# Eight batches written out one after another, with plain numbers in the waits, and a shorter last batch

## The edit

The five `Fori` loops become Python loops, so that each engine's program holds the eight batches one after another, and every wait and address is a constant. In batch 7 all engines leave out what served a next batch: loads, statistics and normalisation of the next input, the `g` units, `next_v_part`, the first keys and queries and two score tiles. The counts of later semaphore targets in that batch are lowered accordingly. The products of batch 7 itself and their order stay.

```diff
-            with pe.Fori(0, B) as b:
+            for b in range(B):
+                last_batch = b == B - 1
                 ...
-                    if fill_of(u) is not None:
+                    if fill_of(u) is not None and not (last_batch and fill_of(u)[0] == "g"):
                         fill(b, u)
                 ...
-                pe.wait_ge(wv_in, b * 16 + 32)
-                pe.wait_ge(next_lo, b * KT + KT)
-                xs, wv = (nhi, nlo), split_place(wv_place[:])
-                next_v_part(next_v(b, 0), 0, range(KT), xs, wv)
+                if not last_batch:
+                    pe.wait_ge(wv_in, b * 16 + 32)
+                    pe.wait_ge(next_lo, b * KT + KT)
+                    xs, wv = (nhi, nlo), split_place(wv_place[:])
+                    next_v_part(next_v(b, 0), 0, range(KT), xs, wv)
                 for p in (PAIRS - 2, PAIRS - 1):
                     for j in range(2):
                         last_projection(b, 1, j, p)
-                next_v_part(next_v(b, 1), 2, range(KT), xs, wv)
+                if not last_batch:
+                    next_v_part(next_v(b, 1), 2, range(KT), xs, wv)
                 gn_matmul(b, GN_OWN, 0)
-                next_v_part(next_v(b, 2), 4, range(1), xs, wv)
+                if not last_batch:
+                    next_v_part(next_v(b, 2), 4, range(1), xs, wv)
                 gn_matmul(b, GN_OWN, 1)
-                next_v_part(next_v(b, 2), 4, range(1, KT), xs, wv, take=False)
-                next_v_part(next_v(b, 3), 6, range(KT), xs, wv)
+                if not last_batch:
+                    next_v_part(next_v(b, 2), 4, range(1, KT), xs, wv, take=False)
+                    next_v_part(next_v(b, 3), 6, range(KT), xs, wv)
                 ...
                 pv1(1, 2, ms=first)
-                pe.wait_ge(wqk_in, b * (16 * PAIRS) + 96)
-                channel_unit(s_unit(b, S_K0), wqk, P, rests(b, GN_AGAIN))
-                channel_unit(s_unit(b, S_Q0), wqk, 0)
+                if not last_batch:
+                    pe.wait_ge(wqk_in, b * (16 * PAIRS) + 96)
+                    channel_unit(s_unit(b, S_K0), wqk, P, rests(b, GN_AGAIN))
+                    channel_unit(s_unit(b, S_Q0), wqk, 0)
                 pv1(1, 2, ms=second)
                 pv1(1, 3, ms=first)
-                scores0(b, 0, 1)
-                scores0(b, 1, 1)
+                if not last_batch:
+                    scores0(b, 0, 1)
+                    scores0(b, 1, 1)
                 pv1(1, 3, ms=second)
```

More of the change, by code:

```diff
@@ L257, in s_unit @@
         def s_unit(b, u):
-            return u % 2, b * (S_BATCH // 2) + (PRO // 2 + u // 2)
+            left_out = [S_NV] + [S_LAST1 + 2 + n for n in range(MT // 2 - 1)] if b == B - 1 else []
+            return u % 2, b * (S_BATCH // 2) + (PRO // 2 + u // 2) - sum(n < u and n % 2 == u % 2 for n in left_out)
         def pro_unit(u):
@@ L280, in post, with norm @@
         def post(b, u):
-            return bank(b, u % 2, BANK_POST[u % 2] + u // 2)
+            left_out = 2 * (b == B - 1 and u % 2 == 1)
+            return bank(b, u % 2, BANK_POST[u % 2] + u // 2 - left_out)
+        def norm(b, which):
+            return b * 2 + which - (b == B - 1 and which == GN_OWN)
         def gn_banks(b, which):
@@ L294, in applied @@
         def applied(b, which):
-            return 0 if which == GN_FIRST else b * A_BATCH + A_PRO + (which - 1) * KT
+            left_out = KT * (b == B - 1 and which == GN_OWN)
+            return 0 if which == GN_FIRST else b * A_BATCH + A_PRO + (which - 1) * KT - left_out
         def rests(b, which):
@@ L418, in _ @@
             sp.wait_ge(w_out, W_OUT)
-            with sp.Fori(0, B) as b:
-                following = sp.snap((b + 1) % B)
-                following_x = x[bass.ds(following, 1)].rearrange("b p k n -> (b p) k n")
+            for b in range(B):
+                last_batch = b == B - 1
                 sp.wait_ge(y_out, b * (16 * KT * NH) + 16)
-                sp.dma_start(y[:], x[bass.ds(b, 1)].rearrange("b p k n -> (b p) k n")).then_inc(y_in, 16)
+                sp.dma_start(y[:], x[b]).then_inc(y_in, 16)
                 for p in range(PAIRS):
@@ L434, in _ @@
                             sp.dma_start(wqkf, WQK_D[p + 2]).then_inc(wqk_in, 16)
-                        else:
-                            sp.dma_start(xa[:], following_x).then_inc(x_in, 16)
+                        elif not last_batch:
+                            sp.dma_start(xa[:], x[b + 1]).then_inc(x_in, 16)
                     for g in range(1, 4 if p < PAIRS - 1 else 3):
@@ L446, in _ @@
                 sp.wait_ge(o_ready[k], n + 1)
-                sp.dma_start(wv_place[:].bitcast(F32), WV_D).then_inc(wv_in, 16)
+                if not last_batch:
+                    sp.dma_start(wv_place[:].bitcast(F32), WV_D).then_inc(wv_in, 16)
                 inverse_in(b * R_BATCH + GROUPS0 - 1, 1)
@@ L452, in _ @@
                 sp.dma_start(pt[:, 2 * KT * C:].bitcast(F32), M2_D).then_inc(m_in, 16)
[L455 to L461, removed]
+                if not last_batch:
+                    proj = s_unit(b, S_LAST1 + 1)
+                    sp.wait_ge(s_ready[proj[0]], proj[1] + 1)
+                    for p in range(2):
+                        sp.dma_start(wpf[p], WP_D[p]).then_inc(wp_in, 16)
+                    unit = next_v(b, MT // 2 - 1)
+                    sp.wait_ge(s_ready[unit[0]], unit[1] + 1)
+                    sp.dma_start(wqkf, WQK_D[0]).then_inc(wqk_in, 16)
                 spread_inverse(b * R_BATCH + GROUPS0, 0)
@@ L464, in _ @@
                     store(b, 0, c)
-                unit = s_unit(b, S_S1 + MT - 1)
-                sp.wait_ge(s_ready[unit[0]], unit[1] + 1)
-                sp.dma_start(xb[:], following_x).then_inc(x_in, 16)
+                if not last_batch:
+                    unit = s_unit(b, S_S1 + MT - 1)
+                    sp.wait_ge(s_ready[unit[0]], unit[1] + 1)
+                    sp.dma_start(xb[:], x[b + 1]).then_inc(x_in, 16)
                 spread_inverse(b * R_BATCH + GROUPS0 + 1, 1)
@@ L470, in _ @@
                 store(b, 1, 1)
-                next_first(s_unit(b, S_K0), s_unit(b, S_Q0))
+                if not last_batch:
+                    next_first(s_unit(b, S_K0), s_unit(b, S_Q0))
                 store(b, 1, 2)
@@ L474, in _ @@
             sp.wait_ge(y_out, 16 + 16 * B * KT * NH)
[L475 to L479, removed]
         @block.tensor
@@ L531, in gn_matmul @@
                     pe.wait_ge(o_free[k], n)
-                pe.wait_ge(gn_stat, b * (2 * (KT + 1)) + which * (KT + 1) + KT + i)
+                pe.wait_ge(gn_stat, norm(b, which) * (KT + 1) + KT + i)
                 src = mv[:, :, 0] if i == 0 else gs[:, 1, :]
@@ L869, in _ @@
             exp(1, 1, att(0, 1), None)
-            with act.Fori(0, B) as b:
+            for b in range(B):
+                last_batch = b == B - 1
                 m, tn = b * M_BATCH, b * T_BATCH
@@ L879, in _ @@
                         exp(u + 2, m + u + 2, att(b, u + 2), tn + u + 1)
-                    if 0 <= u - U_COEF - 2 < KT:
+                    if 0 <= u - U_COEF - 2 < KT and not last_batch:
                         next_hi(b, u - U_COEF - 2)
@@ L887, in _ @@
                 nc.scalar.activation(o_of[1][0][own[1], cols], osum[own[1], :], ACT.Identity, bias=0.0).then_inc(o3_hi, 1)
-                next_v_out(next_v(b, 0), 0)
-                next_v_out(next_v(b, 1), 1)
-                act.wait_ge(gn_coef, b * 2 + (GN_OWN + 1))
+                if not last_batch:
+                    next_v_out(next_v(b, 0), 0)
+                    next_v_out(next_v(b, 1), 1)
+                act.wait_ge(gn_coef, norm(b, GN_OWN) + 1)
                 group_norm(y, GN_OWN)
-                next_v_out(next_v(b, 2), 2)
-                next_v_out(next_v(b, 3), 3)
+                if not last_batch:
+                    next_v_out(next_v(b, 2), 2)
+                    next_v_out(next_v(b, 3), 3)
                 for c in range(KT):
@@ L912, in _ @@
                         exp(i + 2, m + i + 2, s_unit(b, first + i + 2), tn + i + 1)
[L913 to L918, removed]
+                if not last_batch:
+                    act.wait_ge(x_in, b * 32 + 48)
+                    group_norm(xb, GN_NEXT)
+                    qk_hi(s_unit(b, S_K0), 2, BK0, 0)
+                    qk_hi(s_unit(b, S_Q0), 0, BQ0, 0)
+                    for u in range(2):
+                        exp(u, b * M_BATCH + M_BATCH + u, s_unit(b, S_BATCH + u), None)
         @block.vector
@@ L980, in gn_mean @@
             def gn_mean(b, which):
-                dve.wait_ge(gn_step, b * (2 * GN_STEPS) + (which * GN_STEPS + NH * KT))
+                dve.wait_ge(gn_step, norm(b, which) * GN_STEPS + NH * KT)
                 op.memset(spare[:, 6:7], 0.0)
@@ L986, in gn_deviation @@
             def gn_deviation(b, which):
-                step0 = b * (2 * GN_STEPS) + (which * GN_STEPS + NH * KT)
```

(43 more changed lines are left out.)

## What the kernel has to compute

```python
x_norm = group_norm(x, gamma, beta)                       # layer 0, 8 heads
q, k, v = split(einsum('bchw,oc->bohw', x_norm, w_qkv) + b_qkv)
attn = softmax(einsum('bhcn,bhcm->bhnm', q, k) * hd ** -0.5)
x = x + proj(einsum('bhnm,bhcm->bhcn', attn, v))
hn = group_norm(x, gn_gamma, gn_beta)                     # layer 1, 1 head
q, k, v = conv1x1(hn, q_w, q_b), conv1x1(hn, k_w, k_b), conv1x1(hn, v_w, v_b)
attn = softmax(einsum('bci,bcj->bij', q, k) * c ** -0.5)
x = x + conv1x1(einsum('bcj,bij->bci', v, attn), proj_w, proj_b)
```

## The kernel as it stood

| | |
|---|---|
| median of three runs | 3549.59 us |
| profiled execution, its own time | 3545.42 us |
| its span | 3543.6 us |
| TensorE busy | 3441.8 us, 97% |
| VectorE, ScalarE, GpSimd busy | 57%, 43%, 18% |
| 665 to 1090 us, about one batch in the middle | TensorE busy 414.43 us of 425.00, granted clock 1.00 |
| 3335 to 3385 us, last projection to second norm of batch 7 | TensorE busy 45.85 us of 50.00, granted clock 0.97 |
| 3385 to 3490 us, layer 1 of batch 7 | TensorE busy 105.00 us of 105.00, granted clock 1.00 |
| instructions fetched by the two instruction queues | 2.51 and 0.92 MB, for 49,134 instructions |

### Profiler output for the unedited kernel

The page is one execution under the profiler, slowest core; times in us unless marked ns, Lnnn a source line. Parts: engine busy times, 40 slices in busy tenths (PEclk is TensorE's granted clock), DMA queues, the critical chain, the costliest instruction groups (busy, mean ns, idle before and its releaser), DMA issues.

```text
span 3543.6 us, 49134 instructions
## 1 busy us (share of the span) xinstructions
PE 3441.8 (97%) x17380; PEld 2566.8 (72%) x17380; DVE 2029.7 (57%) x2894; ACT 1522.2 (43%) x2369; POOL 622.1 (18%) x416
## 2 busy tenths in 40 slices
PE   8999999999999999999999999999999999999999
PEld 6666886668866687666876678766786668866688
DVE  4576356763567535674366833667346673467634
ACT  1554226542265423653146622566125552255422
POOL 0124001230022300232002310024001240012400
PEclk8999999999999999999999999999999999999999
DMA  9122023230322303222032220322213230132302
GB/s 334 45 75 96 25 75 84 66 105 12 102 66 66 107 7 111 55 66 104 12 120 49 60 101 24 112 57 56 94 42 96 76 91 37 54 97 72 105 15 78
DMA packets 95049, 270.25 MB, mean 76 GB/s; under 512 B 28608, under 2 KB 39104, under 8 KB 83904
## 3 DMA queue, kind: packets, MB, share of 16 engines
q1 hardware_dynamic: 94784, 266.83, 24.2%
HBM read 200.43 MB, written 29.66 MB: 65 GB/s over the span
## 4 chain that ended last, share of the span: by engine, by line
PE 79%; issue 8%; DVE 7%; ACT 3%; DMA 2%; DVEq 0%; ACTq 0%; SPq 0%
PE ops L508 16%; PE sps L545 13%; PE ops L604 11%; PE tps L591 10%; PE sps L581 10%; PE sps L508 7%; PE sps L522 5%; PE tps L508 4%; DVE nmax L1063 3%; DMA rb<-inverse_sums 2%; PE sps L644 1%; DVE p_odd L1069 1%; PE sps L495 1%; ACT otmp L823 1%; ACT pr L800 1%
## 5 line engine op out<-in xcount | busy, mean ns | idle before, releaser
L800 ACT ACTIVATE pr<-sps,nmax 128x1024 f32<-128x1024 f32 x578 | 645.5, 1117 | 706.4 <-DVE nmax L1063 403.4
L1063 DVE TENSOR_REDUCE nmax<-sps 128x1 f32<-128x1024 f32 x514 | 625.4, 1218 | 130.7 <-PE sps L581 103.7
L591 PE MATMUL tps<-idn,pr 128*128 128x128 f32 x4608 | 614.1, 274 | 41.3 <-DVE p_odd L1069 33.0
L591 PEld LDWEIGHTS tps<-idn,pr 128*128 128x128 f32 x4608 | 533.8, 140 | 143.3 <-DVE p_odd L1069 44.1
L1320 POOL TENSOR_TENSOR kq<-osum,rb 64x512 fp32r<-64x512 f32 x64 | 98.3, 1536 | 1985.6 <-DVE osum L1093 1983.8
L508 PE MATMUL sps<-kq,xn 128*128 128x512 f32 x1536 | 362.8, 393 | 0.0
L508 PEld LDWEIGHTS sps<-kq,xn 128*128 128x128 f32 x1536 | 284.8, 188 | 57.3
L508 PE MATMUL ops<-xn,wqk 128*128 128x512 f32 x1152 | 292.1, 400 | 10.5 <-DVE kb L1040 10.5
L581 PE MATMUL sps<-kb,qb 128*128 128x512 f32 x1024 | 293.1, 408 | 0.0
L581 PE MATMUL sps<-kq 128*128 128x512 f32 x1032 | 287.3, 401 | 3.8 <-issue 1.7
L508 PE MATMUL ops<-pt,v 128*128 128x256 f32 (+1 forms) x1536 | 271.3, 337 | 0.0
(11 more groups left out here) (128 smaller groups left out, 4189.4 us busy)
## 6 DMA issues: line engine op xcount, KB each, us to landing
rb<-inverse_sums SPq DMA_DIRECT2D x144, 256.0 KB, 3.7
wqk<-wqk_split SPq DMA_DIRECT2D x33, 1024.0 KB, 4.8
pt<-m_split SPq DMA_DIRECT2D x16, 2048.0 KB, 10.0
kq<-kq SPq DMA_DIRECT2D x68, 256.0 KB, 4.0
y<-in_x SPq DMA_DIRECT2D x8, 2048.0 KB, 7.7
kb<-kb SPq DMA_DIRECT2D x64, 256.0 KB, 4.0
wp<-wp_split SPq DMA_DIRECT2D x32, 512.0 KB, 4.4
xa<-in_x SPq DMA_DIRECT2D x8, 2048.0 KB, 7.8
```

Of the source, the lines that this page charges most:

```text
L591: last = nc.tensor.transpose(tps[h][:, j * P:(j + 1) * P], pr[:, i % 2, (4 * h + j) * P:(4 * h + j + 1) * P], idn[:])
L800: nc.scalar.activation(pr[:, i % 2, :], sps[unit[0]][:], ACT.Exp, bias=nmax[:, i % 4:i % 4 + 1], accum_out=rsum[:, i // GRP % 2, i % GRP:i ...
L1063: op.tensor_reduce(out=nmax[:, i % 4:i % 4 + 1], in_=src[:], axis=AX.X, op=ALU.max, negate=True).then_inc(maxed, 1)
```

## A guess before measuring

TensorE was taken to bound the kernel, busy 414 of 425 us in a middle batch. Savings of 12.7 + 10 + 2 + 16 + 12, about 53 us, from 3549.6 gave 3497 us; predicted 3498 us, range 3476 to 3522 us.

## Measured

The edit saved 1.2% of the run time.

The changed kernel takes 3505.64 us (median of four runs, 3502.21 to 3507.22) against 3548.99 us: 43 us less, a ratio of 0.9878 with a 95% interval of 0.9861 to 0.9895. A second set of runs gave 3503.92 us against 3545.40 us, 0.9888 (0.9871 to 0.9904). The forecast was 3498 us.

What follows compares the result with a forecast made beforehand.

Steps and rivals of the forecast that it cites:

- plain numbers in waits: Waits inside all eight batches: constants shorten VectorE's gaps; of roughly 8 us a batch TensorE waits, 1.5 us go, 12 us in all.
- The end of batch 7: 48 matmuls for next keys and queries (10.9 us) and 8 for scores (1.8 us) go in full, 12.7 us.
- The next batch's values: Batch 7: dropping 96 matmuls, 22 us or more but partly filler during the second norm, gains about 10 us.
- the idle TensorE that was foretold: Second norm of batch 7: without the values' matmuls as filler, 10 us stay as idle TensorE.
- The slow start after it: After the second norm's idle time in batch 7: another slow start of TensorE, costing 1.9 us.
- The slow start of the projection: Batch 7: without the first 24 values matmuls before it, the projection pays their slow start, 1.9 us.
- The last pair of heads without the next norm's work: Batch 7: the lighter last pair of heads may give 2 us.
- The boundary: Where batches meet: VectorE loses 3.3 us, taken for branch and registers; writing out gives some 2 us at eight places, 16 us.
- The way to a slower time: Long straight programs fetched less smoothly starve engines by 10 us per batch: 80 us against 25 us cut, 3605 us; slower 0.03.

## Review

### Why the forecast held, and which of its terms did not

The change gained 43 us, 3549.0 to 3505.6 (41 us in a second set of runs), where 53 us were forecast. Its main cause is the last batch: with the cut alone, and loops kept for the first seven batches, the kernel took 3520.4 us against 3546.0, 25.6 us less. The rest comes from the written-out programs: with those alone and nothing cut it took 3534.4 us, 11.6 us less. Set against each other stretch by stretch, the profiled executions give 24.1 us for the work cut from batch 7, 13.5 us for the seven steps from one batch to the next and 9.3 us for TensorE's clock in batches 1 to 6, less 2.8 us lost in the prologue (nothing in a second profile) and 3.2 us in batch 0.

The two runs add up to 37 us, and both of them hold the step into batch 7, 2.1 us. That the change itself gave 41 to 43 us was not traced to a step; TensorE's clock moves about as much between executions, some 5 us in the prologue and up to 9 us in the batches.

That the time came within 8 us of the forecast of 3498 us is in part luck: 12 us that were guessed for plain numbers in waits did not come, and 9 us that the forecast did not have, from TensorE's clock, did.

The end of batch 7, forecast at 12.7 us: right. The 48 matmuls for the next keys and queries and the 8 for its scores stood in an unbroken TensorE stream; that end is 12.63 us shorter.

The next batch's values, forecast at 10 us out of 22: right in sum, 9.2 us. They had covered the second norm, and the idle TensorE that was foretold (10 us) is there: 4.3, 1.0 and 4.8 us. The slow start after it was under-sized, 1.9 us forecast against 24.81 - 21.76 = 3.05 us. When matmuls whose results nobody reads filled these waits, the 96 products took 22.16 us at a granted clock of 1.00, so 2.65 of the 3.05 us are the clock. The slow start of the projection, counted at 1.9 us, was 1.6 us (24 matmuls in 7.4 us, against 5.7 with the cut alone).

The last pair of heads without the next norm's work, forecast at 2 us: 2.3 us.

The boundary, forecast at 16 us, eight times 2: right in mechanism and size, but there are seven boundaries, not eight, and they gave 13.5 us, 1.9 each. The forecast had left open whether the branch or the registers took VectorE's 3.3 us. With two batches in each turn of the loops, and register values in all waits, the four steps without a branch were 1.9 to 2.1 us shorter and those with one were not; with VectorE's loop alone put back in the changed kernel, all steps with a branch were as long as before. The trace's own records of VectorE in the kernel before (start us, what, us) show the place:

```
3111.06 MEMSET          0.059
3111.11 COMPARE_BRANCH  0.068
3114.32 FUSED_REGOPS    0.063
3114.43 TENSOR_REDUCE   1.225
```

The branch itself takes 0.07 us; the next instruction starts 3.21 us after it, and 2.77 to 3.27 us after it at all seven boundaries. The Trainium skill, "Runtime: NRT & Kernel Launch", section "Instruction fetch mechanics", says that a taken branch whose target is not at hand makes the engine wait until that has been fetched, and gives no time for it. The trace agrees, with about 3 us on VectorE: in the run with VectorE's loop alone put back, an 8 KB packet of an instruction queue starts 1.5 to 1.7 us after each of the six branches taken, the next instruction follows 3.3 to 3.5 us after the branch, and at the branch not taken there is no such packet and VectorE goes on after 0.1 us. ScalarE loses nearly as much: in the kernel before, its next register instruction starts 2.4 to 2.7 us after each branch. But its next work waited for TensorE's transposes until 2.8 to 3.2 us after the branch, so that cost nothing, and with VectorE's loop alone the boundary was as long as with all five.

Plain numbers in all other waits, guessed at 12 us: wrong. From the first to the last group of units the attention of layer 0, 200 us of a batch, became 0.1 to 0.2 us shorter. TensorE's waits for copied keys, for one, are 10.5 us before and after. So the register arithmetic must have stood in gaps in which the engines waited anyway. This is the step of the sum that failed: it took idle time of TensorE that other engines' work sets for the price of the registers.

In its place came 9.3 us that the forecast did not have. Before, the 24 matmuls after TensorE's wait for the projection's sum ran partly at 1.2 GHz in every batch (7.0 to 7.2 us); in the changed kernel they took 5.5 us in batches 1 to 6. That it is the clock is shown on the kernel before: with 8 unread matmuls put into this wait and nothing else changed, the block took 5.6 us in all eight batches, and the kernel 3537.4 us against 3546.0. It isn't a shorter wait that saved it, for the wait was longer in the changed kernel (3.21 to 3.55 us from the start of the last matmul before it to that of the first after it, against 3.05 to 3.33). Nor is it sure to come with the change: written out with nothing cut, the block was slow again in batches 3 to 7 of the profiled execution, the longest of seven. What decides it stays open. The forecast saw this slow start but counted on it staying.

Some 3 us went the other way in batch 0, where the row sums for the last projection landed later, TensorE waited longer, and its clock then fell for longer; at its end the first scores waited 0.7 us for a copy of keys. The traces show what came between: a 16 KB packet of the instruction queue, 0.9 to 1.2 us long, ran while the 2 MB load ahead of the row sums was under way, and another during the copies of keys. In the kernel before, none fell into that 2 MB load in any batch. Over ten profiles that load took 8.53 to 9.12 us in the 11 cases with such a packet in it, and 7.51 to 8.25 us in the other 64. No run moved such a packet alone, so this goes by the traces.

The way to a slower time, straight programs that starve the engines, didn't come: the instruction queues moved 2.75 MB against 3.43 MB, so the loop had saved no fetching, and no batch after the first is longer. By the traces, what fetching cost is the loss in batch 0 just told, some 3 us.

### What to carry to other kernels

A loop's branch costs time on the engine on which the next one waits (VectorE here), while another may lose as much behind a wait of its own (ScalarE here); find the first in the trace before writing all five out, and take nothing for register arithmetic that stands in waits. Work cut from a bounding engine pays in full where its stream is unbroken, and only up to the next chain where it was filler: here 22 us of matmuls gave 9. Where TensorE must wait a few microseconds, unread matmuls into a free bank, and a small load issued ahead of a large one, can pay as much as a loop's branches: the two together took the changed kernel from 3505.6 to 3492.7 us, or from 0.988 to 0.985 of the kernel before, each measured beside it.

### What the runs showed of the hardware beyond that

TensorE's clock fell while TensorE was busy without a gap by the trace: the granted clock was 1.00 from 20 to 28 us and 0.50 from 34 to 43 us. In the prologue it makes a long run of products with a single column, each with a weight load of its own; the timeline of the kernel before (start us, us, what) and a stretch within that run show it at 0.50, which is 1.2 GHz:

```profile
36.22 6.96 PE L488 MATMUL tps<-vec,w_raw 128*128 128x1 f32 x32
```

```profile
37.00:43.00 6.00, 6.00 (x29) 6.00 (x30) 5.04 (x17) 0.00 (x0) 0.17 (x1) 0.50 1.08 310
```

In the stretch from 20 to 52 us, the granted clock differs for the same instructions; the rows are from the kernel before, the change, the program written out with nothing cut, and a second profile of the kernel before:

```profile
20.00:52.00 32.00, 32.00 (x137) 24.37 (x136) 26.54 (x61) 4.17 (x5) 1.02 (x1) 0.73 1.07 354
```

```profile
20.00:52.00 32.00, 32.00 (x133) 25.48 (x132) 25.79 (x60) 4.12 (x5) 1.01 (x1) 0.68 1.07 356
```

```profile
20.00:52.00 32.00, 32.00 (x129) 25.57 (x128) 25.82 (x60) 3.57 (x4) 1.02 (x1) 0.63 1.07 355
```

```profile
20.00:52.00 32.00, 32.00 (x129) 25.67 (x128) 25.70 (x59) 3.57 (x4) 1.02 (x1) 0.63 1.06 354
```

Against the first row this had moved the work by 2.8, 4.1 and 3.8 us at 52 us; the last two lost more up to 80 us, where their granted clock was 0.88 against 0.94, so that their first batch began 5.5 and 5.2 us later. The two profiles of the kernel before differ by 5.2 us in the prologue and by 4.0 us in the whole, those of the change by 2.7 and 2.3 us. Over 30 more executions of the kernel before, the mean granted clock goes down as the time goes up: 0.994 in the five shortest (3542.5 to 3543.7 us), 0.992 in the six longest (3549.6 to 3550.6 us).

The Trainium skill, "TensorE: Matmul & The Clock Gate", section "What's actually happening", says that the engine runs at 1.2 or 2.4 GHz. The trace agrees: the granted clock is 0.50 from 37 to 43 us and 1.00 in the changed kernel's batch 2. It also says that the number of slow matmuls at a kernel's start varies from run to run. What varies here from execution to execution is a later slow stretch, which that sentence does not speak of.

In the changed kernel, a small load of row sums (256 KB) issued 0.36 us behind a 2 MB load took 7.9 to 8.9 us to land, longest in batch 0, where the median of its kind is 3.9 us. Issued ahead of it, it took 4.5 to 5.8 us and was no longer what VectorE waited for; the 2 MB load, 7.6 to 8.7 us before, then took 9.3 to 10.6.
